# Weights of the routed block loaded earlier, into a buffer shared by several stages; padding alone zeroed; semaphores cleared by five engines

## The diff under test

A buffer STAGE is made at the outset. During the attention it holds the split queries and keys (QKS). In the last batch, once the last transposition of them has been emptied from PSUM, SyncE loads the natural weights of the routed block into it, and waits for them before the attention block ends. Later the routed block and the time mixing keep some of their second buffers in it. The eight tiles whose destination has no padding are transposed first; VectorE and ScalarE wait for the zeroing at the ninth and tenth. The router's row WR is loaded in the block after. Clearing is split over five engines.

```diff
 def softcap_attention(..., w_router, next_loads):
-        QKS = sb16("QKS", [P, 2, NT, NH, 4, DK])
+        QKS = g["STAGE"][:].rearrange("p (m i h s d) -> p m i h s d", m=2, i=NT, h=NH, s=4)
...
+                sp.wait_ge(s_auxf, uses("qkT_half1", 7, B - 1)[0])
+                for d, w in next_loads:
+                    sp.dma_start(d, w, ...).then_inc(s_next, 16)
+                sp.wait_ge(s_next, 16 * len(next_loads))
...
-def transpose_weights(nc, sem, g, name, jobs, loads, ring, zeroed=()):
+def transpose_weights(nc, sem, g, name, jobs, ring, zeroed, unpadded):
-            @block.sync
-            def _(sp):
-                for d, s in loads:
-                    sp.dma_start(d, s, ...).then_inc(s_ld, 16)
...
-                pe.wait_ge(s_ld, 16 * len(loads))
...
-                dve.wait_ge(s_ld, 16 * len(loads))
-                if zeroed:
-                    dve.wait_ge(s_zero, len(zeroed))
                 for n, (src, dst, scale) in enumerate(jobs):
+                    if n in (unpadded, unpadded + 1):
+                        dve.wait_ge(s_zero, len(zeroed))
...
+def natural_loads(g, w):
+    G, NQ, N1, N2, N3, NO = natural_weights(g)      # views of STAGE
+    loads = [(G[:, m, :], w["g%d" % (m + 1)]...) for m in range(2)]
+    loads += [(NQ, w["W_qkv"]...), (NO, w["W_out"]...), (N3, w["W3"]...)]
+    for n, t in ((N1, "W1"), (N2, "W2")):
+        loads += [(n[:, 0:full, :], ...), (n[0:rest, full, :], ...)]
...
-                              zeroed=(WQK[:], W1[:], W2[:], W3[:, full, :]))
+                          (WQK[:, 0, :, :, :, DK:2 * DK], WQK[:, 1, :, :, :, DK:2 * DK], W1[:, :, DFF:NF * P],
+                           W2[:, :, DFF:NF * P], W3[:, full, :]), unpadded)
...
-        H = [begin["Z"], sb("H1", [P, NT, D])]
+        H = [begin["Z"], S[:, 0:2 * T].rearrange("p (i c) -> p i c", i=NT)]
...
+                sp.dma_start(WR[:], w["w_router"].unsqueeze(0).to_broadcast([P, D])).then_inc(s["router_row"], 16)
                 for b in range(B):
                     sp.dma_start(GR[:, b, :]..., rows_dram[...])
...
-                    dve.wait_ge(s["router_row"], 16)
+                    dve.wait_ge(s["router_row"], 32)
...
 def phase(nc):
             @block.sync
             def _(sp):
-                for s in made:
+                for s in made[0::5]:
                     sp.sem_clear(s)
+            @block.gpsimd
+            def _(pool):
+                for s in made[1::5]:
+                    pool.sem_clear(s)
...
```

More of the change, by code:

```diff
@@ L175, in _, with softcap_attention @@
                 last.then_inc(s_rt, 1)
-def softcap_attention(nc, sem, g, x, w_q, w_k, w_v, w_o, w_router):
+def softcap_attention(nc, sem, g, x, w_q, w_k, w_v, w_o, w_router, next_loads):
     QC = 512
@@ L335, in softcap_attention @@
         s_w, s_wo_ld, s_x = sem("a_w_loaded"), sem("a_wo_loaded"), sem("a_x_loaded")
+        s_next = sem("a_next_weights_loaded")
         s_ones, s_wt, s_wte = sem("a_ones"), sem("a_w_transposed"), sem("a_wT")
@@ L363, in _ @@
                     sp.dma_start(WR, w_router.unsqueeze(0).to_broadcast([P, D])).then_inc(s_wr, 16)
+                sp.wait_ge(s_auxf, uses("qkT_half1", 7, B - 1)[0])
+                for d, w in next_loads:
+                    sp.dma_start(d, w, allow_slow_non_contiguous=(len(w.shape) == 2 and w.shape[1] == 2)).then_inc(s_next, 16)
+                sp.wait_ge(s_next, 16 * len(next_loads))
             @block.gpsimd
@@ L901, in transpose_weights @@
     with ExitStack() as st:
-        s_ld = sem(name + "_loaded")
-        if zeroed:
-            s_zero = sem(name + "_zeroed")
+        s_zero = sem(name + "_zeroed")
         s_t = sem(name + "_transposed")
@@ L907, in transpose_weights @@
         with nc.Block() as block:
-            @block.sync
-            def _(sp):
-                for d, s in loads:
-                    sp.dma_start(d, s, allow_slow_non_contiguous=(len(s.shape) == 2 and s.shape[1] == 2)).then_inc(s_ld, 16)
             @block.gpsimd
@@ L938, in _ @@
             def _(act):
-                act.wait_ge(s_ld, 16 * len(loads))
-                if zeroed:
-                    act.wait_ge(s_zero, len(zeroed))
                 for n, (src, dst, scale) in enumerate(jobs):
+                    if n in (unpadded, unpadded + 1):
+                        act.wait_ge(s_zero, len(zeroed))
                     if n % 2:
@@ L955, in _like, with natural_weights @@
     return src.rearrange("p (a b c) -> p a b c", a=dst.shape[1], b=dst.shape[2])
+def natural_weights(g):
+    flat, NF = g["STAGE"][:].bitcast(F32), -(-DFF // P)
+    out, at = [], 0
+    for shape in ((2, 2), (6, D), (NF, D), (NF, D), (2, DFF), (2, D)):
+        n = shape[0] * shape[1]
+        out.append(flat[:, at:at + n].rearrange("p (m c) -> p m c", m=shape[0]))
+        at += n
+    return out
+def natural_loads(g, w):
+    G, NQ, N1, N2, N3, NO = natural_weights(g)
+    full, rest = DFF // P, DFF % P
+    loads = [(G[:, m, :], w["g%d" % (m + 1)].rearrange("(h p) -> p h", p=P)) for m in range(2)]
+    loads += [(NQ, w["W_qkv"].rearrange("(m p) c -> p m c", p=P)), (NO, w["W_out"].rearrange("(m p) c -> p m c", p=P)),
+              (N3, w["W3"].rearrange("(m p) c -> p m c", p=P))]
+    for n, t in ((N1, "W1"), (N2, "W2")):
+        loads += [(n[:, 0:full, :], w[t][0:full * P].rearrange("(m p) c -> p m c", p=P)),
+                  (n[0:rest, full, :], w[t][full * P:DFF])]
+    return loads
 def routed_block(nc, sem, g, w, begin):
@@ L978, in routed_block @@
         WR = sb("WR", [P, D])
[L979 to L1006, removed]
@@ new lines, in routed_block @@
+        G, NQ, N1, N2, N3, NO = natural_weights(g)
+        full, rest = DFF // P, DFF % P
+        jobs = []
+        for h in range(2):
+            for m in range(2):
+                jobs.append((NQ[:, 4 + m, h * P:(h + 1) * P], WV[:, h, m * P:(m + 1) * P], G[:, 0, h:h + 1]))
+                jobs.append((NO[:, m, h * P:(h + 1) * P], WOUT[:, h, m * P:(m + 1) * P], 1.0))
+        unpadded = len(jobs)
+        for h in range(2):
+            cols = slice(h * P, (h + 1) * P)
+            for m in range(4):
+                dst = WQK[:, h, m // 2, 2 * (m % 2):2 * (m % 2) + 2, :, 0:DK]
+                jobs.append((NQ[:, m, cols], dst, G[:, 0, h:h + 1]))
@@ L1008, in routed_block @@
             for m in range(NF):
                 rows = min(P, DFF - m * P)
-                for c in range(2):
-                    jobs.append((N3[:, c, m * P:m * P + rows], W3[0:rows, m, c * P:(c + 1) * P], 0.5))
-            transpose_weights(nc, sem, g, "r_weights", jobs, loads, [g["BK"][0][i] for i in range(4)],
-                              zeroed=(WQK[:], W1[:], W2[:], W3[:, full, :]))
+                for n, d in ((N1, W1), (N2, W2)):
+                    jobs.append((n[0:rows, m, cols], d[:, h, m * P:m * P + rows], G[:, 1, h:h + 1]))
@@ L1015, in routed_block @@
+        for m in range(NF):
+            rows = min(P, DFF - m * P)
+            for c in range(2):
+                jobs.append((N3[:, c, m * P:m * P + rows], W3[0:rows, m, c * P:(c + 1) * P], 0.5))
+        transpose_weights(nc, sem, g, "r_weights", jobs, [g["BK"][0][i] for i in range(4)],
+                          (WQK[:, 0, :, :, :, DK:2 * DK], WQK[:, 1, :, :, :, DK:2 * DK], W1[:, :, DFF:NF * P], W2[:, :, DFF:NF * P],
+                           W3[:, full, :]), unpadded)
         IOTA, LOW = sb("IOTA", [P, P]), sb("LOW", [P, P], BF16)
@@ L1020, in routed_block @@
         AC = [sb(f"AC{s}", [P, 2, D]) for s in range(2)]
-        H = [begin["Z"], sb("H1", [P, NT, D])]
+        S = g["STAGE"][:].bitcast(F32)
+        H = [begin["Z"], S[:, 0:2 * T].rearrange("p (i c) -> p i c", i=NT)]
         JUNK = [sb(f"JUNK{s}", [P, 2, D], BF16) for s in range(2)]
@@ L1025, in routed_block @@
         RL, CNT = sb("RL", [P, 4, NT]), sb("CNT", [P, 3, NT])
-        PM = [begin["XR"][:, 0, :].rearrange("p (i r) -> p i r", i=NT), sb("PM1", [P, NT, P])]
-        PT = [begin["XR"][:, 1, :].rearrange("p (i r) -> p i r", i=NT), sb("PT1", [P, NT, P])]
+        PM = [begin["XR"][:, 0, :].rearrange("p (i r) -> p i r", i=NT), S[:, 6 * T:7 * T].rearrange("p (i r) -> p i r", i=NT)]
+        PT = [begin["XR"][:, 1, :].rearrange("p (i r) -> p i r", i=NT), S[:, 7 * T:8 * T].rearrange("p (i r) -> p i r", i=NT)]
         SEL = [sb(f"SEL{s}", [P, D]) for s in range(2)]
@@ L1034, in routed_block @@
         V = [sb(f"V{s}", [P, NH, DK + 1]) for s in range(2)]
[L1035 to L1038, removed]
+        EX, ET = [[t[:, 0:NH * P].rearrange("p (h k) -> p h k", h=NH) for t in (begin[first][:].rearrange("p h t -> p (h t)"), second)]
+                  for first, second in (("HT", S[:, 2 * T:4 * T]), ("SA", S[:, 4 * T:6 * T]))]
+        TH = [EX[s].rearrange("p h k -> p (h k)")[:, 0:NF * P] for s in range(2)]
+        GH = [ET[s].rearrange("p h k -> p (h k)")[:, 0:NF * P] for s in range(2)]
         MX = [sb(f"MX{s}", [P, 2, NH]) for s in range(2)]
@@ L1042, in routed_block @@
```

(33 more changed lines are left out.)

## The program it belongs to

```python
mod = (_silu(L0_c) @ L0_wmod).reshape(8, 6, 1, -1)       # sa, ca, ga, sb, cb, gb
h = _layernorm(x) * (1 + ca) + sa
x = x + ga * _L0_attn_ref(h, w_q, w_k, w_v, w_o)         # 16 heads, tanh softcap, causal
h = _layernorm(x) * (1 + cb) + sb
x = x + gb * _L0_ffn_ref(h, ...)
...
def _L0_ffn_ref(x, w_router, W_qkv, W_out, g1, g2, W1, W2, W3):
    scores = x @ w_router
    _, idx = jax.lax.top_k(scores, 128)
    x_sel = jnp.take_along_axis(x, idx[:, :, None], axis=1)
    qkv = (rmsnorm(x_sel, g1) @ W_qkv.T)                 # 16 heads of 16, causal softmax
    x_attn = o @ W_out.T
    h2 = rmsnorm(x_sel + x_attn, g2)
    x_ff = jax.nn.silu(h2 @ W1.T) * (h2 @ W2.T) @ W3.T   # W1, W2: (682, 256), W3: (256, 682)
    return x.at[...].set(x_sel + x_attn + x_ff)
...
# layer 1: time mixing (_L1_attn_ref), then experts (_L1_ffn_ref) over all tokens
```

## The kernel as it stood

| | |
|---|---|
| median of three runs | 1920.11 us (1917.11 to 1923.0) |
| the profiled execution, its own time | 1919.46 us |
| its span in the trace | 1917.8 us |
| mean granted TensorE clock | 0.924 |
| busy share of the span: PE, DVE, ACT, POOL | 79%, 72%, 72%, 14% |
| attention, last batch, ends | 1184.0 us |
| first transposition of the routed weights | 1202.88 us |
| last instruction that counts as busy (VectorE) ends | 1907.08 us |

### Profiler output for the unedited kernel

One profiled execution on the slowest core, in us unless ns is written; L12 is line 12 of the kernel. 1 busy time (PEld: TensorE's weight loads), 2 busy tenths in 40 slices (PEclk: granted clock), 3 DMA queues, 4 the chain that ended last, 5 costly groups with the idle time before them and its releaser, 6 DMA issues. The chain is left out here.

```text
span 1917.8 us, 29855 instructions
## 1 busy us (share of the span) xinstructions
PE 1507.7 (79%) x10326; PEld 859.0 (45%) x10334; DVE 1385.4 (72%) x3050; ACT 1381.8 (72%) x1242; POOL 264.1 (14%) x357
## 2 busy tenths in 40 slices
PE   5548889799698797896996754469999989999872
PEld 4313333343243343332432312367888745565552
DVE  1755748868868778688687414477777779999984
ACT  0059999999999999999999993235344555666720
POOL 0102313213223132132122111000000000000000
PEclk9879999999999899899899897689999998999986
DMA  3400000000000000000000001300000000001000
GB/s 112 154 1 1 1 1 7 2 7 1 2 7 1 2 7 1 3 6 2 7 1 1 6 1 50 81 8 7 11 5 0 1 0 23 22 22 44 22 22 23
DMA packets 34157, 32.40 MB, mean 17 GB/s; under 512 B 2996, under 2 KB 33248, under 8 KB 34016
## 3 DMA queue, kind: packets, MB, share of 16 engines
q1 hardware_dynamic: 34016, 30.54, 5.3%
HBM read 22.05 MB, written 8.49 MB: 16 GB/s over the span
## 5 line engine op out<-in xcount | busy, mean ns | idle before, releaser
L414 ACT ACTIVATE a_TP<-SC 128x2048 f32<-128x2048 f32 x288 | 560.5, 1946 | 132.2 <-PE SC L526 132.0
L420 ACT ACTIVATE a_TP<-a_TP 128x2048 f32<-128x2048 f32 x288 | 571.9, 1987 | 0.0
L548 PE MATMUL OB<-a_TP,a_VA 128*17 128x512 f32 (+3 forms) x3072 | 322.8, 510 | 10.8 <-issue 7.8
L526 PE MATMUL SC<-a_QT,a_KT 64*128 64x512 f16 (+3 forms) x1536 | 182.1, 338 | 160.9 <-ACT a_TP L414 159.1
L389 POOL TENSOR_SCALAR_AFFINE_SELECT a_TP<-a_TP 128x512 f32<-128x512 f32 x256 | 180.2, 722 | 721.4 <-ACT a_TP L420 721.4
L526 PEld LDWEIGHTS SC<-a_QT,a_KT 64*128 64x128 f16 x1536 | 53.2, 96 | 379.6 <-ACT a_TP L414 342.1
L471 PE MATMUL AUX<-a_WQKV,a_HT 128*128 128x512 f32 x256 | 125.2, 615 | 10.9 <-DVE a_VR L714 7.7
L548 PEld LDWEIGHTS OB<-a_TP,a_VA 128*17 128x17 f32 x3072 | 62.6, 97 | 139.8 <-issue 111.1
L803 DVE COPY a_OS<-OB 128x512 f32<-128x512 f32 x64 | 43.9, 686 | 61.0 <-PE OB L548 60.8
L720 DVE COPY a_KT<-AUX 128x1024 f16<-128x1024 f16 x64 | 44.1, 690 | 56.6 <-PE AUX L486 55.7
L486 PE MATMUL AUX<-ident,a_QKS 128*128 128x128 f16 x1024 | 70.8, 224 | 12.9 <-DVE a_VR L714 12.8
(11 more groups left out here) (349 smaller groups left out, 2924.7 us busy)
## 6 DMA issues: line engine op xcount, KB each, us to landing
X<-in_L_attn_x_dram SPq DMA_DIRECT2D x8, 1024.0 KB, 5.5
out_dram<-t_EKV SPq DMA_DIRECT2D x8, 1024.0 KB, 4.4
wmod<-in_L_wmod_dram SPq DMA_DIRECT2D x2, 1536.0 KB, 8.3
r_ROWS<-mod_dram SPq DMA_DIRECT2D x8, 256.0 KB, 4.9
r_N<-in_L_ffn_W_dram SPq DMA_DIRECT2D x2, 640.0 KB
r_GR<-mod_dram SPq DMA_DIRECT2D x8, 128.0 KB, 5.2
a_VR<-mod_dram SPq DMA_DIRECT2D x7, 128.0 KB, 2.9
a_VR<-in_L_ffn_w_router_dram SPq DMA_DIRECT2D x7, 128.0 KB, 3.4
```

Source lines behind the costliest of these rows:

```text
L414: nc.scalar.activation(TP[:, u % NTP], SC[:], ACT.Tanh, scale=1.0 / (50.0 * DK ** 0.5 * SPLIT_SCALE ** 2)).then_inc(s_th, 1)
L420: nc.scalar.activation(t, t, ACT.Exp, scale=50.0).then_inc(s_ex, 1)
L526: last = nc.tensor.matmul(SC[:, j, at:at + n], KT[rows, pair, i * P:(i + 1) * P], QT[rows, pair, n0:n0 + n], start=True, stop=True)
L548: last = nc.tensor.matmul(OB[m % 2][32 * j:32 * j + DK + 1, to:to + n], VA[:, i, 4 * q + j, :], TP[:, u % NTP, j, at:at + n], start=(i == ...
```

## A guess before measuring

One chain was taken to bound the kernel: attention's end, semaphore clears, weight load, 54 transposes, routed block. Terms 15.9 + 1.9 + 6.7 + 0.5 - 0.5 = 24.5 us took 1920.1 to 1895.6; predicted 1896 us, range 1889 to 1904.

## On the chip

New time over old: 0.9891, so faster.

| | before | after |
|---|---|---|
| median of 4 runs | 1919.82 us (1917.11 to 1923.0) | 1899.88 us (1895.35 to 1901.03) |
| ratio | | 0.9891, 95% interval 0.9869 to 0.9913 |
| span of the profiled execution | 1917.8 us | 1898.1 us |
| mean granted TensorE clock | 0.924 | 0.929 |

The change takes 19.9 us off the median and 19.7 us off the profiled span. Timeline of the kernel after, from the last batch of the attention to the routed block's first row; a row of SyncE's queue (SPq) is the issue of a load.

What follows compares the result with a forecast made beforehand.

Steps and rivals of the forecast that it cites:

- The main cause, the load wait: Ahead of the routed block's transposes: moving the load into the last attention batch takes 15.9 us off the chain.
- The second cause, the clears: After the attention and at the span's end: clears at about 0.06 us, split over five engines, save 1.9 and 6.7 us.
- a fifth of them leaves 1.7: At the span's end: 142 clears fill 8.5 us; split over five engines, 1.7 us remain, so 6.7 us go.
- The zeroing: Ahead of the transposes: shrunk from a full 1.80 us memset and more to small strips behind eight tiles, costing nothing.
- Two small terms: Around the transposes: begun warm they may gain 0.5 us; WR's issue ahead of the gate rows costs about 0.5 us.
- the routed block and the time mixing keep their instructions: After the transposes: both stages keep their instructions, and the sum has no term for them.
- its way to the other side: From the routed stretch on: TensorE without rest gets clock 0.88 over 650 us, costing 37 us, ending at 1933; slower 0.02.

## Looking back

### Why the prediction held, and which of its terms were off

The prediction was 1896 us with a range of 1889 to 1904 us; 1899.88 us was measured. The sum of the predicted terms was 24.5 us, and the profiled span lost 19.7 us.

- **The main cause, the load wait.** It was said that TensorE, VectorE and ScalarE wait 15.9 us for the routed weights with nothing beside the load, and that this leaves the chain. Only the zeroing ran beside it, for 4.7 us on GpSimd, and the wait did leave: from the first zeroing to the first transposition 15.92 us became 0.04 us, the largest term of the gain. With the loads alone put back into the block of the transpositions, a wait of 13.56 us returned and the kernel took 1910.64 us, where the kernel before took 1921.59 us beside it; about half of the gain was left, and the other half, 9.8 us with some 5.6 us of uncertainty, is what the early loads are worth by the times. In the attention the loads cost nothing that shows: it ended at 1181.9 to 1186.0 us in five traces with the loads inside it and at 1184.0 to 1184.7 us in three without. The Trainium skill, page "DMA: Bandwidth & Descriptors", section "Rules for kernel authors", has the same advice: issue the transfer early, compute, wait late. The trace agrees, with 19.61 us of idle ahead of TensorE's first transposition before and 2.36 us after.
- **The second cause, the clears, and the term that was mis-sized.** The prediction put a clear at 0.06 us and half a microsecond on two barriers, so it had the split save 1.9 us after the attention and 6.7 us at the end (8.5 less 1.7, which is 6.8). The first two sizes were right: SyncE took 2.4 us of the 2.96 us gap for 41 clears and 8.6 us at the end for 143. What failed is "a fifth of them leaves 1.7": it took every engine to clear at SyncE's pace. TensorE took 0.12 us for one and VectorE 0.10 us, so the split clears lasted 3.4 us at the end, and 1.0 us after the attention. Measured savings were 1.37 us after the attention and 5.51 us at the end. With only the clearing split, in the kernel before, the two stretches took 1.59 and 5.20 us and the time was 1909.84 us; with SyncE alone clearing, in the changed kernel, they took 3.42 and 10.60 us.
- **The zeroing was rightly taken as free**, and had to be made so: with whole destinations zeroed after early loads, VectorE waited 2.96 us at the ninth tile.
- **Two small terms.** The transpositions gained 0.78 us where 0.5 was put, and WR's issue ahead of the gate rows cost 0.18 us where 0.5 was put.
- **The step that failed: "the routed block and the time mixing keep their instructions", taken as if their time stayed as well.** The instructions stayed, and so did the time from the first scan of the time mixing on (351.88 and 351.99 us), but not that of the routed block: from its first row to that scan 331.05 us became 336.71 us, at a granted clock of 0.89 instead of 0.91, with TensorE busy 6.0 us longer for the same matmuls. The prediction had this as its way to the other side, as clock lost for want of a rest. The loss was real in the profile, about 15% of the 37 us that it was given. The reason was not confirmed. With an idle wait of 14.35 us put ahead of the transpositions the stretch still took 337.2 us in the profile, which is of that kernel's slowest execution; by the times that wait cost only 8.4 us, with some 5.6 us of uncertainty, where the wait and the transpositions are 15.3 us longer in the profile, so that a part of it may come back. The buffer's new place does not explain it: with the new buffer and the loads back behind the attention, the stretch took 331.3 us. Over eight kernels it ran from 331.05 to 338.0 us: 331.05, 331.3 and 334.8 us in the three that load behind the attention, 336.7 to 338.0 us in the five that load inside it. The two groups do not overlap, so the early loads may well shift where the clock falls, but no run isolates how, and with one trace of each kernel chance is not ruled out: it stays open.

In the profiled pair the attention was 2.1 us shorter by chance and made up for part of this loss; without either, the terms of the change sum to 23.4 us.

### What to carry to other kernels

Where a block begins with a load that all engines wait for, look for a buffer that dies in the stage before and start the load there; the price is only what sits next in line, here the zeroing, which must shrink or move in the same step. Look also at stretches with no rows at the seams and at the end of the span: 143 clears on one engine were 8.6 of the last 10.7 us, and five engines could share them. Split them by pace and not evenly: here TensorE, at 0.12 us for each of its 28, ended 1.8 us behind SyncE with its 29. Take the gain from the stretches that the change acts on, and expect stages paced by TensorE to move by some microseconds either way with the granted clock.

### What the runs showed of the hardware that was not expected

- A semaphore clear does not cost the same on every engine. At the end of the changed kernel's span one came every 0.06 us on SyncE, 0.07 us on ScalarE and GpSimd, 0.10 us on VectorE and 0.12 us on TensorE.
- The same work of the routed block took 331 to 338 us as the granted clock went from 0.91 to 0.89. TensorE was at 2.4 GHz for most of it and at 1.2 GHz for 58 to 76 us of it, by the record of the clock. The Trainium skill, page "TensorE: Matmul & The Clock Gate", Part 1, says that "the default state is throttled, and activity releases the throttle"; by that a rest earns nothing. The trace with an idle wait of 14.35 us agrees, at 0.89 and 337.2 us; that of the kernel before, with 15.92 us of waiting for the load, does not speak for it, at 0.91 and 331.05 us.
- Ten loads of the routed weights took 15.92 and 16.17 us from the first zeroing to the first transposition in two traces, and nine of them, with WR's broadcast row left out and the zeroing small, 13.56 us. In the kernel before, the rate fell to 144 GB/s for 1.5 us right behind the packets of the load issued ahead of WR; without WR it stayed at 331 GB/s or more. That WR accounts for most of the 2.4 us is likely by this, and no run shows it by itself.
